# Low halves of the output weights all on VectorE, in a cross-attention and feed-forward kernel

## The edit

All 32 low halves of `wo` are written by VectorE. The addition of the first output half into x, two instructions in a row before, has the low halves of units 24 and 25 between its two instructions.

```diff
 for kind_, i_ in UNITS:
-    odd = i_ % 2 == 1
     HI_BY.append(None if kind_ in RAW else "pool" if kind_ == "uv" else "act")
-    LO_BY.append(None if kind_ in RAW else "dve" if kind_ == "wo" and odd else "pool")
+    LO_BY.append(None if kind_ in RAW else "dve" if kind_ == "wo" else "pool")
...
                         dve.wait_ge(S["w_used"], at("wo", H - 1) + 1)
-                        add_output(0, 0, 4, 4)
+                        dve.tensor_tensor(X[:, 0:4, :], X[:, 0:4, :], PS[:, 4:8, 0:N], ALU.add).then_inc(S["x_half"], 1)
+                        split(at("wo", H + 9))
+                        dve.wait_ge(S["x_half"], 1)
+                        dve.tensor_tensor(X[:, 0:4, :], X[:, 0:4, :], PS[:, 4:8, N:2 * N], ALU.add).then_inc(S["x_add"], 1)
                         dve.wait_ge(S["x_add"], 1)
```

## The program it belongs to

```python
# 8 batch elements, 224 queries of width 1024, 750 keys, 16 heads of 128
x = x + xattn(layernorm(x), ctx, seg_id)      # W_dq, W_uq, W_qr, W_kvc, W_kr, W_uk, W_uv, W_o
#   scores = (q_nope . k_nope + rope(q_rope) . rope(k_rope)) / sqrt(192)
#   each query sees the keys seg_id-8 .. seg_id; attn = softmax(scores)
#   out = (attn @ v).reshape(b, 224, 2048) @ W_o            # W_o: 2048 x 1024
bw = where(weight >= 0, 1, -1) * mean(|weight|, axis=1)     # weight: 1024 x 1024
x = x + layernorm(x) @ bw.T + bias
```

## The kernel as it stood

| | |
|---|---|
| time, median of 3 runs (lowest to highest) | 216.66 us (216.19 to 217.53) |
| profiled execution: its own time | 217.63 us |
| span of its slowest core, of all cores | 215.8 us, 211.7 to 215.8 us |
| busy: PE, DVE, ACT, POOL | 196.4, 130.3, 108.8, 90.0 us |
| chain that ended last: PE, DMA, DVE, POOL | 64%, 16%, 8%, 2% |
| low halves on POOL (L354) | 32, busy 43.4 us |
| low halves on DVE (L634) | 16, busy 13.4 us |
| granted TensorE clock, 150 to 190 us | 1.00 |

### One profiled run, no edit

The page is one execution under the profiler, slowest core; times in us unless marked ns, Lnnn a source line. Parts: engine busy times, 40 slices in busy tenths (PEclk is TensorE's granted clock), DMA queues, the critical chain, the costliest instruction groups (busy, mean ns, idle before and its releaser), DMA issues.

```text
span 215.8 us, 3655 instructions; the slowest of 8 cores (211.7 to 215.8 us)
## 1 busy us (share of the span) xinstructions
PE 196.4 (91%) x1289; PEld 183.7 (85%) x1289; DVE 130.3 (60%) x279; ACT 108.8 (50%) x232; POOL 90.0 (42%) x91
## 2 busy tenths in 40 slices
PE   0689999999999999878999998998999799999992
PEld 0468888899999999768999988998998798888992
DVE  0000688364698873848778875448123688797495
ACT  0211215432666664844777765457498744335350
POOL 9702324405647564269991000024242763422122
PEclk9999999999999999999999999999999999999999
DMA  5999952356879898493033314475999999300004
GB/s 115 254 305 337 335 196 70 107 147 171 246 222 255 237 277 262 135 291 92 3 99 99 100 18 171 128 183 140 271 313 307 318 330 319 137 0 0 3 29 143
DMA packets 19578, 38.67 MB, mean 179 GB/s; under 512 B 2425, under 2 KB 8296, under 8 KB 19560
## 3 DMA queue, kind: packets, MB, share of 16 engines
q1 hardware_dynamic: 16746, 33.23, 50.4%
q0 software_dynamic: 1024, 3.15, 5.3%
q10 hardware_dynamic: 1790, 2.06, 3.5%
HBM read 36.36 MB, written 2.07 MB: 178 GB/s over the span
## 4 chain that ended last, share of the span: by engine, by line
PE 64%; DMA 16%; DVE 8%; ACT 5%; issue 3%; POOL 2%; ACTq 0%; POOLq 0%
PE ps L1086 10%; DMA w_raw<-in_wo 9%; PE ps L1023 8%; PE ps L1230 7%; PE ps L1179 5%; DMA split_f<-in_ctx 5%; PE ps L1052 4%; PE ps L1148 4%; PE ps L1231 3%; PE ps L965 3%; PE ps L967 3%; PE ps L966 3%; DMA w_raw<-in_uk 2%; PE ps L1068 2%; PE ps L1271 2%
## 5 line engine op out<-in xcount | busy, mean ns | idle before, releaser
L354 POOL TENSOR_TENSOR w_low<-w_raw,w_high 128x512 fp32r<-128x512 f32 x32 | 43.4, 1359 | 72.5 <-ACT w_high L435 71.9
L1230 PE MATMUL ps<-heads_split,w_high 128*128 128x448 f32 x128 | 40.9, 378 | 2.1 <-POOL w_low L354 1.6
L435 ACT ACTIVATE w_high<-w_raw 128x512 fp32r<-128x512 f32 x40 | 24.9, 629 | 22.8 <-DMA w_raw<-in_wo 15.8
L1023 PE MATMUL ps<-split_f 128*125 128x256 f32 x96 | 27.1, 430 | 8.0 <-DMA split_f<-in_kvc 6.2
L1231 PE MATMUL ps<-heads_split,w_low 128*128 128x224 f32 x128 | 33.8, 264 | 0.0
L1023 PEld LDWEIGHTS ps<-split_f 128*125 128x125 f32 x96 | 19.4, 213 | 11.7 <-DMA split_f<-in_kvc 6.2
L1086 PE MATMUL ps<-parts,w_raw 128*128 128x224 f32 x144 | 28.6, 353 | 0.0
L1230 PEld LDWEIGHTS ps<-heads_split,w_high 128*128 128x128 f32 x128 | 24.0, 188 | 5.2 <-POOL w_low L354 2.4
L1086 PEld LDWEIGHTS ps<-parts,w_raw 128*128 128x128 f32 x144 | 26.6, 190 | 0.1
L634 DVE TENSOR_TENSOR w_low<-w_raw,w_high 128x512 fp32r<-128x512 f32 x16 | 13.4, 838 | 18.6 <-ACT w_high L435 18.3
L1231 PEld LDWEIGHTS ps<-heads_split,w_low 128*128 128x128 f32 x128 | 24.4, 191 | 0.0
(11 more groups left out here) (152 smaller groups left out, 420.3 us busy)
## 6 DMA issues: line engine op xcount, KB each, us to landing
w_raw<-in_wo SPq DMA_DIRECT2D x32, 256.0 KB
gathered<-in_ffn SPq DMA_DIRECT2D x8, 512.0 KB, 3.5
split_f<-in_ff SPq DMA_DIRECT2D x8, 512.0 KB, 6.8
w_raw<-in_uq SPq DMA_DIRECT2D x16, 192.0 KB
split_f<-in_ctx SPq DMA_DIRECT2D x5, 500.0 KB, 12.7
w_raw<-in_uk SPq DMA_DIRECT2D x8, 256.0 KB
w_raw<-in_uv SPq DMA_DIRECT2D x8, 256.0 KB
w_raw<-in_dq SPq DMA_DIRECT2D x6, 256.0 KB
```

Source lines behind the costliest of these rows:

```text
L354: pool.tensor_tensor(WLO[:, u % NW, 0:WIDTH[u]], WRAW[:, u % NW, 0:WIDTH[u]], WHI[:, u % NW, 0:WIDTH[u]].bitcast(f32), ALU.subtract).then_ ...
L435: act.activation(WHI[:, u % NW, 0:WIDTH[u]], WRAW[:, u % NW, 0:WIDTH[u]], ACT.Copy).then_inc(S["w_hi_act"], 1)
L1023: last = pe.matmul(PS[0:CK, 6 + e, 0:KVC], CTX[:, c, CK * k:CK * (k + 1)], KVW[:, k, :], start=(k == 0), stop=(k == KD - 1))
L1230: pe.matmul(out_, whi, x2, start=first, stop=False)
```

## Expected

Transfers were taken to bound the output-weight stretch, about 145 to 193 us. Last additions starting 0.3 to 0.6 us earlier gave 216.66 - 0.5, about 216.2 us, with a range of 214.9 to 217.4.

## Measured

New time over old: 0.995, so faster.

The kernel took 215.25 us (median of 20 runs) where the kernel before took 216.72 us beside it: a ratio of 0.995, with a 95% interval of 0.9925 to 0.9974. The medians are over all runs, the ratio is over those outside a slower state that some executions fall into, and of the profiles only the first of the kernel before was taken in that state. The ratio means 0.6 to 1.6 us less, a small gain that is clear of noise. The profiled execution took 214.38 us, with spans of 209.6 to 212.4 us on its eight cores.

The account below looks back on a forecast made before the run.

Parts of the forecast that it names:

- The end of the stream: Last two output units: a TensorE wait goes and VectorE saves time, so the last additions start 0.3 to 0.6 us earlier.
- TensorE's wait of 0.24 us: Second last output unit, on the path that sets the end: TensorE's 0.24 us wait for GpSimd's half goes.
- VectorE's order behind it: Behind that wait, VectorE saves about 1.71 - 2 x 0.69 = 0.3 us on its last two units.
- A queue of transfers takes that back.: Earlier output units: low halves come some 0.6 us sooner, but a queue of transfers takes that back.
- So transfers bound the stretch.: Output weights, about 145 to 193 us: transfers set the pace; a low half counts only where TensorE waits for it.
- The addition taken apart isn't waited for until the end.: First output half's addition into x: splitting its two instructions delays nobody, since nothing waits for it until the end.
- VectorE's room: Stretch of some 48 us: VectorE has room for about 11 us of added low halves; some of that comes back.
- The way to the other side: Value heads: low halves of units 0, 2, 4 could add up to 2.1 us before the weight stream, giving 218.7 us.

## Review

### Why the prediction was right in its outcome and wrong in its mechanism

The main cause of the gain: VectorE delivers the late low halves on time, because three things came together. Each takes 0.69 us instead of GpSimd's 1.3, none is held up by GpSimd any more, and those of units 24 and 25 stand behind one addition of the first output half instead of behind both. Lateness here is how much later TensorE starts a unit than an even pitch of 1.2533 us a unit from unit 0 would have it, the mean of eight cores. At the last unit it is 1.77 us, where the kernel before was 2.29 and 3.22 us late in two profiles; the 0.5 to 1.4 us saved there are of the size of the measured 0.6 to 1.6 us, and no other part of the kernel was shown to give any. With low halves moved from unit 18 on and the additions apart, TensorE was 1.90 us late, and the ratio of 0.9924 (0.9879 to 0.9969) is that of the whole change within its interval. In the traces neither part does it alone. With all low halves on VectorE but the additions in a row TensorE was 2.59 us late (ratio 0.9963, 0.992 to 1.0007); with the additions apart alone 3.30 us, against 3.22 for the kernel before on the same chip (ratio 0.9976, 0.9936 to 1.0016). The intervals of these ratios overlap with the whole change's; it is the waits in the traces, one profile of each, that tell the parts apart.

- **The time.** 216.2 us was forecast, 0.5 us less than before; the measured ratio of 0.995 is 1.1 us less. The range of 214.9 to 217.4 held it, and within 1% was right. The saving was half the size of the measured one, and put in the wrong place. That it came so near was in part luck: the places that it counted on had almost nothing to give, and the gain came from steps that it put at nothing.
- **The end of the stream.** The step that failed is that the gain lies in the last two units, in TensorE's wait of 0.24 us and VectorE's order behind it. From unit 28 to unit 31 the kernel before lost only 0.15 and 0.07 us in two profiles, the mean of eight cores, and the last additions begin 0.04 us after TensorE's last product before and after the change, so VectorE's shorter order behind it saved nothing. The row of 0.24 us was a real wait of the slowest core of that profile, which lost 1.2 us in these units, while the other seven lost nothing; it was taken for all of them.
- **"A queue of transfers takes that back."** Partly wrong. The shorter low half saved 0.6 us by unit 17 and 0.8 to 0.9 by unit 23, and the lateness of 0.5 to 0.6 us at unit 17 was seen in all three profiles with the low halves of even units 0 to 16 moved and GpSimd left without other work there. What comes next depends on unit 26, which waits for its transfer: there the changed kernel lost 0.83 us and the kernel before 0.06 and 0.19. With these early low halves moved alone nothing was left at the end (2.90 us late), but it was mostly not transfers that took it back: 0.6 us went at units 18 and 20, where TensorE waited for GpSimd's low halves again (at unit 20 behind a late transfer), 1.2 us at unit 25 behind the additions, and 0.2 us at unit 26.
- **"So transfers bound the stretch."** Only from unit 16 on, and then not always. At units 8 to 15 it is ScalarE, which also takes the magnitudes of the feed-forward weight (L572) between its high halves. Its timeline on the slowest core after the change, start us and us:

```profile
154.46 0.62 ACT L434 ACTIVATE w_high<-w_raw 128x512 fp32r<-128x512 f32 x1
154.98 1.04 ACT L572 ACTIVATE gathered<-gathered 128x1024 f32<-128x1024 f32 x1
155.93 0.19 ACT L572 ACTIVATION_READ_ACCUMULATOR gathered<-gathered 128x1 f32 x1
156.02 0.62 ACT L434 ACTIVATE w_high<-w_raw 128x512 fp32r<-128x512 f32 x1
```

  A unit every 156.02 - 154.46 = 1.56 us, where TensorE takes one every 1.25: its slack is gone by units 12 to 15, where the lateness begins, and there every low half that comes 0.6 us sooner counts. At unit 26 of the changed kernel ScalarE had waited 1.5 to 3.5 us for the transfer on the seven cores that lost time there.
- **"The addition taken apart isn't waited for until the end."** True of the addition, and it missed what stood behind it. In the kernel before the low half of unit 25 came after both additions, a sum over parts of x and a block of signs, and TensorE lost 0.54 and 1.19 us there in two profiles; with all low halves on VectorE and the additions still in a row it lost 1.8 us at unit 24. The changed kernel lost 0.03 us at unit 24 and 0.05 at unit 25.
- **VectorE's room.** That VectorE has room for some 11 us of added low halves, and gets part of it back where GpSimd falls silent, was right: the low half that took 1.71 us beside GpSimd's took 0.68 alone, and the signs, 0.68 to 1.81 us each before, took 0.68 to 0.69. VectorE's busy time over the whole span rose by 133.4 - 130.3 = 3.1 us, though it had 16 more low halves of 0.69 us. How much hangs on this was not foreseen: with an unneeded subtraction on GpSimd, begun beside each even unit's low half, the changed kernel took 220.25 us, 1.67% more than the kernel before. The Trainium skill, in "SBUF — State Buffer", section "SBUF: two separate sides", says that an instruction of VectorE with two inputs in SBUF and one of GpSimd that reads SBUF exclude each other, for the whole instruction, on a shared pair of ports. The trace of the kernel before agrees: VectorE's subtraction began at 189.13 us, GpSimd's ran from 188.54 to 190.30, and VectorE's ended at 190.84, 0.54 us after GpSimd's, where it takes 0.69 alone.
- **The way to the other side.** The fear was that VectorE's low halves of units 0, 2 and 4, now among its work for the value heads, hold up the whole weight stream. They cost nothing: that stage took 11.5 us on every core after the change, and 11.5 to 12.5 before.

What stays open is how the 0.5 to 1.4 us divide among the three things: no run separates VectorE's shorter low half from GpSimd's silence. The transfers at unit 26 take back a part that differs from run to run, and the two profiles of the kernel before, from two groups of runs, differ by 0.9 us at the end.

### What to carry to other kernels

When work moves from GpSimd to VectorE, count what GpSimd's silence gives back to VectorE's own instructions, here the low halves and the signs: 16 more low halves cost VectorE 3 us of busy time, not 11. On an engine that works in order, look at what stands in front of each small result that another engine needs at once, and put long work that nobody waits for behind it or between. Read slack unit by unit over all cores before naming what bounds a stretch; one engine's side work can bound a part of a stretch that transfers seem to bound.

### What the runs showed of the hardware that was not expected

The slowdown of VectorE by GpSimd is not limited to the two instructions that meet. With GpSimd kept busy the mean low half grew only from 690 to 891 ns, yet low halves ended up to 6.4 us after their high halves (the mean of eight cores at one unit), since each of VectorE's instructions waits for the ones before it.

In that run the slowest core also lost part of TensorE's clock. TensorE had waited 1.90 us for a low half, up to 179.45 us; the rows of that core from 175 to 190 us are (stretch, its length, PE busy, PEld busy, DVE, ACT, POOL, granted clock, DMA share, GB/s):

```profile
175.00:180.00 5.00, 3.10 (x19) 2.50 (x18) 5.00 (x5) 2.36 (x4) 3.32 (x3) 1.00 1.00 344
180.00:185.00 5.00, 5.00 (x24) 4.65 (x23) 4.97 (x5) 2.69 (x5) 3.47 (x3) 0.66 0.65 218
185.00:190.00 5.00, 3.85 (x25) 3.42 (x24) 5.00 (x8) 2.12 (x3) 0.73 (x1) 1.00 0.09 32
```

A mean of 0.66 over 5 us says that about two thirds of them ran at 1.2 GHz and the rest at 2.4. On the slowest core of the kernel before's second profile a wait of 1.68 us, up to 184.22 us, was followed by a granted clock of 1.00 from 185 to 190 us, so a wait of nearly this length doesn't always cost the clock.
